# Two more PSUM banks for the last two channel-tile projections of a group, in an eight-core state-space layer on Trainium2

## The chip, the cores and the metric

The kernel runs on the 8 cores of one Trainium2 chip, each on its own share of the work, with no exchange between them. The metric is the device time in microseconds (us) of the slowest core. Each core has TensorE (PE in the profile, matmuls, with weight loads shown as PEld), VectorE (DVE), ScalarE (ACT), GpSimd (POOL) and SyncE (SP, which here only issues transfers). The engines run independent instruction streams and meet only at semaphores. TensorE writes its results to PSUM, eight banks of 128 x 512 float32; VectorE and ScalarE read them there.

## The reference

A Mamba-like layer on x of shape (2, 512, 512), then a dense layer with low-rank additions; both are followed by a residual sum and a layer norm. Cut to what matters here:

```python
h = rmsnorm(x) * norm_w
proj = h @ in_proj_w.T                       # gate (8192), hBC (8192 + 1024 + 1024), dt (128)
hBC = silu(causal_conv(hBC, conv_w, conv_b)) # 4 taps along the sequence
hid, B, C = split(hBC)                       # 8 groups of 16 heads of 64; one B, one C per group
y = scan(hid * dt, A * dt, B, C) + D * hid   # chunked: a part within 128 tokens, a part from the past
y = group_rmsnorm(y * silu(gate)) * gnorm_w
x = layernorm(x + x + y @ out_proj_w.T)
x = layernorm(x + x @ kernel + bias + low_rank(x))
```

Every core computes one chunk of 128 tokens of the output, and needs the conv and the B and hidden channels for the whole window of 512 tokens up to there.

## The kernel before, in words

Float32 products are made of three fp32r matmuls each (high x high, high x low, low x high; `split3`, L318 to L320). For that every weight tile exists twice: ScalarE rounds the loaded tile to its high half (`split_tile`, L570, `wch`) and GpSimd subtracts that from the raw tile to get the low half (`tile_lo`, L1040, `wcl`). The semaphore `wc_lo` counts finished low halves. Gate weights go the same way (L577 and L1047) and output weights too (L586 and L1052).

The main loop runs over `NG` = 8 groups `g` and, in each, `NT` = 10 slots `t`, one channel tile of 128 channels each: tile 0 is B, tile 1 is C, tiles 2 to 9 are hidden channels. `LAST` is group 7. All four compute engines have this loop written out by hand, each in its own order, and each engine executes strictly in that order. For one tile the work goes

1. TensorE: `project(m)` with m = 1 + 10 g + t, 12 matmuls of 512 columns (132 for tile 1) into one PSUM bank, `bank[m % 2]`;
2. ScalarE: `conv_last`, the conv's last tap and its bias, from the bank to SBUF (L600);
3. VectorE: `conv_rest`, the three other taps, each reading the bank again (L787), the last one counted in `taps`;
4. ScalarE: `conv_silu` (L615), counted in `silu`;
5. TensorE: `turn_hidden`, four transposes into bank 2 or 3 (L363), two slots later; VectorE: `take_hidden` (L802) takes them out.

A projection may overwrite its bank only when the conv of the tile two before it is done: `pe.wait_ge(taps, m - 2)`.

Around that, in every group: two `gate_half` (slots 4 and 5, banks 7 and 6), which ScalarE takes out as silu(gate) (counted in `sgd_b`, `sgd_a`); the decay matrix (VectorE's `log_decay`, L819, at slots 5 and 6, over `dec`; ScalarE's abs and exp; VectorE's `times_cb`, L826, at slot 9); and, for the group before, `own_part`: `within` (L403, bank 6 at slot 0, bank 7 at slot 3), `from_past` (L391), `turn_y` (L416, bank 6 at slot 3, bank 7 at slot 6), its evacuation by `y_hi` (ScalarE) and `y_lo` (VectorE, L859, counted in `ylo`), and `project_out` (bank 5, at slots 6 and 8 and at slots 0 and 1 of the next group). Banks 6 and 7 so hold nothing between the gate's evacuation or `y_lo` of slot 6 and `within` of the next group.

TensorE's order at a group's end is: project tile 8, transpose tile 6, `project_out` (6 matmuls), project tile 9, transpose tile 7, `from_past`; then, in the next group, project tile 0, `project_out`, transpose tile 8, `within` half 0, project tile 1. VectorE's is: taps of tile 6, take tile 4, `y_lo`, `log_decay` half 1, taps of tile 7, take tile 5, taps of tile 8, take tile 6, `times_cb` twice, taps of tile 9. GpSimd's is: low half of a gate weight, low half of tile 9, low half of an output weight, then tile 0 of the next group, and on.

Of the kernel before, what the change touches and what calls it, by code (L numbers as in the profile page):

```python
# [29 lines left out]
P = 128  # L30
NCORES = 8
NB, SEQ, D = 2, 512, 512
# [8 lines left out]
NT = CT + 2  # L41
# [9 lines left out]
HIST = TAPS  # L51
NRAW, NW = 4, 3
NCV = 4
# [20 lines left out]
def build(nc, x, live, lora_gate, norm_w, w_tiles, w_gate, conv_tab, dt_bias, a_log, d_skip, w_out,  # L74
          ffn_w, ffn_b, lora_a, lora_b, lora_as, lora_bs, ident, causal, rank_sel, cs_scr, out):
    with ExitStack() as ctx:
# [148 lines left out]
        def out_bank(g):  # L225
            return bank[1] if g == LAST else bank[5]

        def tab(g, col, n=1):
            return ctab[:, g * CVC + col:g * CVC + col + n]

# [84 lines left out]
        def _(pe):  # L315
# [5 lines left out]

            def project(m):

                t = (m - 1) % NT
                cols = slice(OWN - HIST, SEQ) if m > 0 and t == 1 else slice(0, SEQ)
                pe.wait_ge(wc_lo, m + 1)
                if m == 2:
                    pe.wait_ge(s_relu, 1)
                elif m > 2:
                    pe.wait_ge(taps, m - 2)  # L330
                o = bank[m % 2][:, 0:cols.stop - cols.start]
                for k in range(KD):
                    if m == 0:
                        pe.wait_ge(s_hTl, k + 1)
                    ins = split3(o, wch[:, m % NW, k, :], wcl[:, m % NW, k, :],
                                 hTh[:, k, cols], hTl[:, k, cols], k == 0, k == KD - 1)
                ins.then_inc(proj, 1)
# [57 lines left out]
            def within(g, h):  # L395

                pe.wait_ge(mm, 2 * g + h + 1)
                pe.wait_ge(hcs, 2 * g + h + 1)
                pe.wait_ge((sgd_a, sgd_b)[h], g + 1)
                need(pe, ylo, 2 * g - 1 + h)  # L400
                for j in range(HH):
                    k = h * HH + j
                    ins = nc.tensor.matmul(bank[6 + h][:, j * HD:(j + 1) * HD],  # L403
                                           dec[:, k * P:(k + 1) * P], hc[:, k * HD:(k + 1) * HD],
                                           start=True, stop=True)
                ins.then_inc(ydiag, 1)
# [156 lines left out]
        def _(act):  # L563
# [24 lines left out]
            def conv_last(n):  # L588

                g, t = divmod(n, NT)  # L590
                act.wait_ge(proj, n + 2)
                if n >= NCV:
                    g0, t0 = divmod(n - NCV, NT)
                    if t0 > 1:
                        act.wait_ge(turn, g0 * NTURN + t0)
                    else:
                        act.wait_ge(silu, n - NCV + 1)
                w = t * (TAPS + 1)
                n_out, skip = (P, HIST) if t == 1 else (SEQ, 0)
                nc.scalar.activation(conv[:, n % NCV, 0:n_out], bank[(n + 1) % 2][:, skip:skip + n_out],  # L600
                                     ACT.Identity, scale=tab(g, w + TAPS - 1), bias=tab(g, w + TAPS)
                                     ).then_inc(tap3, 1)

# [170 lines left out]
        def _(dve):  # L774
            V = nc.vector

            def conv_rest(n):
# [3 lines left out]
                dve.wait_ge(tap3, n + 1)  # L781
                for s, done in ((1, tap2), (2, tap1), (3, taps)):
                    if t == 1:
                        o, i = conv[:, n % NCV, 0:P], bank[(n + 1) % 2][:, HIST - s:HIST - s + P]
                    else:
                        o, i = conv[:, n % NCV, s:SEQ], bank[(n + 1) % 2][:, 0:SEQ - s]
                    V.scalar_tensor_tensor(out=o, in0=i, scalar=tab(g, w + TAPS - 1 - s), in1=o,  # L787
                                           op0=ALU.mult, op1=ALU.add).then_inc(done, 1)
                    if s < 3:
                        dve.wait_ge(done, n + 1)  # L790
# [449 lines left out]
```

## Time and profile before

| | |
|---|---|
| median of 3 runs | 486.75 us (486.5 to 488.39) |
| the profiled execution | 488.08 us, span of its slowest core (core 2) 486.0 us |
| spans of the eight cores | 478.8 to 486.0 us |
| busy share of the span | TensorE 92%, VectorE 74%, GpSimd 73%, ScalarE 63% |
| transfers | 68.96 MB, 142 GB/s mean |

The span runs from a core's first to its last instruction; the execution's own time is 2.1 us longer. Times of rows are microseconds from the start of the span, and the first number of a timeline row is its start, the second its length (of several instructions if it ends in a count above x1). Matmuls overlap in the pipeline: a 512-column matmul is shown 0.39 us long, while the next one starts 0.23 us after it. The brackets at the end of a timeline row give the idle time before it and what ended it.

### The profile page before, as it was taken

The page shows a single profiled execution, that of the slowest core. Times are in us where ns is not written, and L with a number is a line of the kernel's source. Part 1 is how long each engine was busy: PE and PEld are TensorE (multiplying, and loading weights), DVE is VectorE, ACT ScalarE, POOL GpSimd, SP SyncE. Part 2 cuts the span into 40 slices and gives each one's busy share as a digit, 9 for nine tenths or more (in the row PEclk, how much of TensorE's full clock was granted, in tenths as well). Part 3 has the DMA queues.
Part 4 walks back from the last instruction along what each step waited for, and adds up shares of the span by engine and source line. Part 5 has one row for each costly group of instructions (what it writes and reads, how often), then busy time and mean ns, then how long its engine had stood idle before and what let it go on. Part 6 is the DMA issues. An engine that isn't in the chain of part 4 may idle for free.

```text
span 486.0 us, 6552 instructions; the slowest of 8 cores (478.8 to 486.0 us)
## 1 busy us (share of the span) xinstructions
PE 447.9 (92%) x2150; PEld 351.6 (72%) x2150; DVE 358.0 (74%) x511; ACT 305.7 (63%) x501; POOL 356.6 (73%) x246
## 2 busy tenths in 40 slices
PE   2878998999999999999999989999999989989873
PEld 2646775888687877788687868787778868778551
DVE  2498657856986689758976698668975897697763
ACT  4536376747856588657955686658865795667230
POOL 6474276775998679966996789866996699697741
PEclk9988998998999999999999999999999999999999
DMA  8953705254443533453455454372346345321220
GB/s 217 310 168 93 239 23 177 106 189 156 146 113 126 215 114 119 146 216 131 130 153 174 134 172 121 80 263 95 134 151 217 129 131 152 132 86 52 80 64 22
DMA packets 24592, 68.96 MB, mean 142 GB/s; under 512 B 3216, under 2 KB 3744, under 8 KB 23152
## 3 DMA queue, kind: packets, MB, share of 16 engines
q1 hardware_dynamic: 24144, 67.95, 42.7%
q10 hardware_dynamic: 288, 0.52, 0.4%
q8 instruction: 17, 0.28, 0.2%
q0 software_dynamic: 128, 0.09, 0.2%
q14 instruction: 15, 0.12, 0.1%
HBM read 68.22 MB, written 0.33 MB: 141 GB/s over the span
## 4 chain that ended last, share of the span: by engine, by line
PE 72%; DVE 15%; ACT 6%; issue 4%; DMA 1%; POOL 1%; POOLq 0%; SPq 0%; ACTq 0%; DVEq 0%
PE bank L318 17%; PE bank L320 17%; PE bank L319 17%; PE bank L391 8%; PE bank L403 5%; DVE dec L819 4%; PE bank L363 4%; DVE conv L787 3%; DVE sg L926 2%; DVE ygl L859 2%; ACT ygh L651 2%; PE bank L354 1%; DMA sg<-x 1%; ACT dec L636 1%; PE bank L416 1%
## 5 line engine op out<-in xcount | busy, mean ns | idle before, releaser
L787 DVE SCALAR_TENSOR_TENSOR conv<-bank,ctab,conv 128x511 f32<-128x511 f32 (+3 forms) x240 | 169.7, 707 | 67.8 <-ACT conv L600 62.1
L318 PE MATMUL bank<-hTh,wch 128*128 128x512 f32 (+1 forms) x324 | 133.7, 413 | 13.2 <-DVE conv L787 9.5
L1040 POOL TENSOR_TENSOR wcl<-rawc,wch 128x512 fp32r<-128x512 f32 x81 | 112.8, 1394 | 41.5 <-ACT wch L570 41.3
L320 PE MATMUL bank<-hTh,wcl 128*128 128x512 f32 (+1 forms) x324 | 126.9, 392 | 0.0
L319 PE MATMUL bank<-hTl,wch 128*128 128x512 f32 (+1 forms) x324 | 126.4, 390 | 0.0
L600 ACT ACTIVATE conv<-bank,ctab 128x512 f32<-128x512 f32 x80 | 59.7, 746 | 77.5 <-PE bank L320 77.0
L1047 POOL TENSOR_TENSOR wgl<-rawg,wgh 128x1024 fp32r<-128x1024 f32 x32 | 80.6, 2518 | 25.5 <-ACT wgh L577 25.5
L1052 POOL TENSOR_TENSOR wol<-rawo,woh 128x1024 fp32r<-128x1024 f32 x30 | 75.7, 2522 | 18.3 <-ACT woh L586 18.3
L318 PEld LDWEIGHTS bank<-hTh,wch 128*128 128x128 f32 x324 | 63.5, 196 | 30.5 <-issue 17.4
L320 PEld LDWEIGHTS bank<-hTh,wcl 128*128 128x128 f32 x324 | 63.5, 196 | 13.1
L319 PEld LDWEIGHTS bank<-hTl,wch 128*128 128x128 f32 x324 | 63.7, 197 | 12.7 <-issue 1.7
L570 ACT CAST wch<-rawc 128x512 fp32r<-128x512 f32 x81 | 49.4, 609 | 1.2 <-DMA rawc<-w_tiles 1.2
L802 DVE TENSOR_TENSOR hd<-bank,tmq 128x512 f32<-128x512 f32 x64 | 43.6, 681 | 2.2 <-PE bank L363 2.2
L391 PE MATMUL bank<-hd,gpast 128*128 128x512 f32 x96 | 44.3, 598 | 0.0
L615 ACT ACTIVATE conv<-conv 128x512 f32<-128x512 f32 x64 | 40.3, 630 | 2.0 <-DVE conv L787 2.0
L363 PE MATMUL bank<-id_sb,conv 128*128 128x128 f32 x256 | 39.0, 276 | 0.0
L363 PEld LDWEIGHTS bank<-id_sb,conv 128*128 128x128 f32 x256 | 31.8, 142 | 7.5
L651 ACT ACTIVATE ygh<-bank,ctab 128x128 fp32r<-128x128 f32 x64 | 18.2, 366 | 26.8 <-PE bank L416 26.8
L577 ACT CAST wgh<-rawg 128x1024 fp32r<-128x1024 f32 x32 | 33.3, 1039 | 2.8 <-DMA rawg<-w_gate 2.8
L819 DVE TENSOR_TENSOR dec<-dec,tmq 128x1024 f32<-128x1024 f32 x16 | 33.8, 2114 | 0.0
L403 PEld LDWEIGHTS bank<-hc,dec 128*128 128x128 f32 x256 | 30.4, 192 | 3.4 <-issue 3.4
L826 DVE TENSOR_TENSOR dec<-dec,cbm 128x1024 f32<-128x1024 f32 x15 | 27.7, 1884 | 4.8 <-ACT dec L631 4.8
(133 smaller groups left out, 669.6 us busy)
## 6 DMA issues: line engine op xcount, KB each, us to landing
rawc<-w_tiles SPq DMA_DIRECT2D x81, 256.0 KB, 3.2
rawg<-w_gate SPq DMA_DIRECT2D x32, 512.0 KB, 4.3
rawo<-w_out SPq DMA_DIRECT2D x32, 512.0 KB, 3.5
dec<-cs_scr SPq DMA_DIRECT2D x8, 1024.0 KB, 7.5
dec<-lora_a SPq DMA_DIRECT2D x1, 1024.0 KB, 9.9
ysv<-lora_b SPq DMA_DIRECT2D x1, 1024.0 KB, 14.5
weff<-ffn_w SPq DMA_DIRECT2D x1, 1024.0 KB, 14.0
sg<-x ACTq DMA_DIRECT2D x2, 256.0 KB, 5.8
```

Of the source, the lines that this page charges most:

```text
L318: nc.tensor.matmul(out_, wh, xh, start=first, stop=False)
L319: nc.tensor.matmul(out_, wh, xl, start=False, stop=False)
L320: return nc.tensor.matmul(out_, wl, xh, start=False, stop=last)
L363: ins = nc.tensor.transpose(o[:, c * P:(c + 1) * P], conv[:, n % NCV, c * P:(c + 1) * P], id_sb[:, :])
L391: ins = nc.tensor.matmul(bank[4 + h][:, :], gpast[:, c * P:(c + 1) * P], hd[:, c, hs(h)], start=(c == 0), stop=(c == PRE - 1))
L403: ins = nc.tensor.matmul(bank[6 + h][:, j * HD:(j + 1) * HD], dec[:, k * P:(k + 1) * P], hc[:, k * HD:(k + 1) * HD], start=True, stop=True)
L600: nc.scalar.activation(conv[:, n % NCV, 0:n_out], bank[(n + 1) % 2][:, skip:skip + n_out], ACT.Identity, scale=tab(g, w + TAPS - 1), bias= ...
L787: V.scalar_tensor_tensor(out=o, in0=i, scalar=tab(g, w + TAPS - 1 - s), in1=o, op0=ALU.mult, op1=ALU.add).then_inc(done, 1)
L819: V.tensor_tensor(o, o, tmq[:, F_CS, k:k + HH].unsqueeze(2).to_broadcast([P, HH, P]), ALU.subtract).then_inc(dm, 1)
L1040: G.tensor_tensor(wcl[:, m % NW].rearrange("p k n -> p (k n)"), rawc[:, m % NRAW, :], wch[:, m % NW].rearrange("p k n -> p (k n)").bitcast ...
L1047: G.tensor_tensor(wgl[:, k, :], rawg[:, q % 2, :], wgh[:, k, :].bitcast(F32), ALU.subtract).then_inc(wg_lo, 1)
L1052: G.tensor_tensor(out_weights(wol, wcl, wgl, q), rawo[:, q % 2, :], out_weights(woh, wch, wgh, q).bitcast(F32), ALU.subtract).then_inc(wo_ ...
```

## The change

Projections of tiles 8 and 9 of groups 0 to 6 go to banks 6 and 7; all others stay in the alternating pair. The waits are rewritten to match: tile 8 waits for the gate's first half to have been taken out of bank 6, tile 9 for the second half and for `y_lo` of bank 7; tiles 0 and 1 of the next group wait for the conv of tiles 6 and 7; and `within`, which writes banks 6 and 7 again, waits for the conv of tile 8 or 9. Reads of the conv follow the bank. No work is added or removed, and the order on each engine is as before.

```diff
+        def proj_bank(m):
+
+            g, t = divmod(m - 1, NT)
+            if m > 0 and t > NT - 3 and g < LAST:
+                return bank[6 + t - (NT - 2)]
+            return bank[m % 2]
...
             def project(m):
 
-                t = (m - 1) % NT
+                g, t = divmod(m - 1, NT)
                 cols = slice(OWN - HIST, SEQ) if m > 0 and t == 1 else slice(0, SEQ)
                 pe.wait_ge(wc_lo, m + 1)
                 if m == 2:
                     pe.wait_ge(s_relu, 1)
+                elif g < LAST and t == NT - 2:
+                    pe.wait_ge(sgd_a, g + 1)
+                elif g < LAST and t == NT - 1:
+                    pe.wait_ge(sgd_b, g + 1)
+                    need(pe, ylo, 2 * g)
+                elif g > 0 and t < 2:
+                    pe.wait_ge(taps, m - 4)
                 elif m > 2:
                     pe.wait_ge(taps, m - 2)
-                o = bank[m % 2][:, 0:cols.stop - cols.start]
+                o = proj_bank(m)[:, 0:cols.stop - cols.start]
...
                 need(pe, ylo, 2 * g - 1 + h)
+                if g < LAST:
+                    pe.wait_ge(taps, (g + 1) * NT - 1 + h)
                 for j in range(HH):
...
-                nc.scalar.activation(conv[:, n % NCV, 0:n_out], bank[(n + 1) % 2][:, skip:skip + n_out],
+                nc.scalar.activation(conv[:, n % NCV, 0:n_out], proj_bank(n + 1)[:, skip:skip + n_out],
...
-                        o, i = conv[:, n % NCV, s:SEQ], bank[(n + 1) % 2][:, 0:SEQ - s]
+                        o, i = conv[:, n % NCV, s:SEQ], proj_bank(n + 1)[:, 0:SEQ - s]
```

What stands in the instruction streams, at three places of the turn from one group to the next. Line numbers of the changed kernel are 7 to 16 higher. First TensorE, the end of `project_out` at slot 8 (bank 5) and the start of the projection of tile 9, before:

```order
L319 MATMUL bank5<-wol,ygh 128x512
L320 MATMUL bank5<-woh,ygl 128x512
L318 MATMUL bank5<-woh,ygh 128x512
L319 MATMUL bank5<-wol,ygh 128x512
L320 MATMUL bank5<-woh,ygl 128x512
L318 MATMUL bank0<-hTh,wch 128x512 [waits taps,wc_lo]
L319 MATMUL bank0<-hTl,wch 128x512
L320 MATMUL bank0<-hTh,wcl 128x512
```

and of the change:

```order
L326 MATMUL bank5<-wol,ygh 128x512
L327 MATMUL bank5<-woh,ygl 128x512
L325 MATMUL bank5<-woh,ygh 128x512
L326 MATMUL bank5<-wol,ygh 128x512
L327 MATMUL bank5<-woh,ygl 128x512
L325 MATMUL bank7<-hTh,wch 128x512 [waits ylo,sgd_b,wc_lo]
L326 MATMUL bank7<-hTl,wch 128x512
L327 MATMUL bank7<-hTh,wcl 128x512
```

The projection goes to bank 7 in place of bank 0, and its first matmul waits for `ylo` and `sgd_b` in place of `taps`; the wait for the low half of the weight (`wc_lo`) stays. Second VectorE, taps of tile 8, take-out of tile 6, `times_cb` twice, taps of tile 9, take-out of tile 7, before:

```order
L787 SCALAR_TENSOR_TENSOR conv<-bank1,ctab,conv 128x511 [waits tap3]
L787 SCALAR_TENSOR_TENSOR conv<-bank1,ctab,conv 128x510 [waits tap2]
L787 SCALAR_TENSOR_TENSOR conv<-bank1,ctab,conv 128x509 [waits tap1]
L802 TENSOR_TENSOR hd<-bank3,tmq 128x4x128 [waits dhs,yoff,turn]
L826 TENSOR_TENSOR dec<-dec,cbm 128x1024 [waits cbd,dex] x2
L787 SCALAR_TENSOR_TENSOR conv<-bank0,ctab,conv 128x511 [waits tap3]
L787 SCALAR_TENSOR_TENSOR conv<-bank0,ctab,conv 128x510 [waits tap2]
L787 SCALAR_TENSOR_TENSOR conv<-bank0,ctab,conv 128x509 [waits tap1]
L802 TENSOR_TENSOR hd<-bank2,tmq 128x4x128 [waits dhs,yoff,turn]
```

and of the change:

```order
L803 SCALAR_TENSOR_TENSOR conv<-bank6,ctab,conv 128x511 [waits tap3]
L803 SCALAR_TENSOR_TENSOR conv<-bank6,ctab,conv 128x510 [waits tap2]
L803 SCALAR_TENSOR_TENSOR conv<-bank6,ctab,conv 128x509 [waits tap1]
L818 TENSOR_TENSOR hd<-bank3,tmq 128x4x128 [waits dhs,yoff,turn]
L842 TENSOR_TENSOR dec<-dec,cbm 128x1024 [waits cbd,dex] x2
L803 SCALAR_TENSOR_TENSOR conv<-bank7,ctab,conv 128x511 [waits tap3]
L803 SCALAR_TENSOR_TENSOR conv<-bank7,ctab,conv 128x510 [waits tap2]
L803 SCALAR_TENSOR_TENSOR conv<-bank7,ctab,conv 128x509 [waits tap1]
L818 TENSOR_TENSOR hd<-bank2,tmq 128x4x128 [waits dhs,yoff,turn]
```

Only the banks that the taps read have moved, from 1 and 0 to 6 and 7. Third TensorE, the transposes of tile 8, `within` half 0 (bank 6) and the start of the projection of tile 1, in slots 0 and 1 of the next group, before:

```order
L363 MATMUL bank3<-id_sb,conv 128x128 [waits silu,hev]
L363 MATMUL bank3<-id_sb,conv 128x128 x3
L403 MATMUL bank6<-hc,dec 128x64 [waits sgd_a,ylo,hcs,mm]
L403 MATMUL bank6<-hc,dec 128x64 x7
L318 MATMUL bank0<-hTh,wch 128x132 [waits taps,wc_lo]
```

and of the change:

```order
L377 MATMUL bank3<-id_sb,conv 128x128 [waits silu,hev]
L377 MATMUL bank3<-id_sb,conv 128x128 x3
L419 MATMUL bank6<-hc,dec 128x64 [waits ylo,sgd_a,taps,hcs,mm]
L419 MATMUL bank6<-hc,dec 128x64 x7
L325 MATMUL bank0<-hTh,wch 128x132 [waits taps,wc_lo]
```

`within` has one wait more, for `taps`, behind transposes that wait for `silu` of the same tile.

## Rows read from the trace of the kernel before

**Rows 1.** Page: the span, and busy time by engine.
```profile
span 486.0 us, 6552 instructions; the slowest of 8 cores (478.8 to 486.0 us)
...
PE 447.9 (92%) x2150; PEld 351.6 (72%) x2150; DVE 358.0 (74%) x511; ACT 305.7 (63%) x501; POOL 356.6 (73%) x246
```

**Rows 2.** View of all cores: span and mean granted TensorE clock.
```profile
core 0: 485.4 us, clock 0.976
...
core 2: 486.0 us, clock 0.973
```

**Rows 3.** Waits of TensorE, core 2, then core 0: us, times, longest us.
```profile
PE bank L318 <- DVE conv L787: 9.5, 8, 2.5
...
PE bank L318 <- DVE conv L787: 11.0, 8, 2.4
```

**Rows 4.** Timeline of TensorE, core 2: starts that waited (idle before, releaser).
```profile
127.52 0.47 PE L318 MATMUL bank<-hTh,wch 128*128 128x512 f32 x1 [1.01 <-DVE conv L787]
...
180.93 0.47 PE L318 MATMUL bank<-hTh,wch 128*128 128x512 f32 x1 [0.76 <-DVE conv L787]
...
232.58 0.40 PE L320 MATMUL bank<-woh,ygl 128*128 128x512 f32 x1
233.74 0.47 PE L318 MATMUL bank<-hTh,wch 128*128 128x512 f32 x1 [0.77 <-DVE conv L787]
...
284.58 0.40 PE L320 MATMUL bank<-woh,ygl 128*128 128x512 f32 x1
286.27 0.47 PE L318 MATMUL bank<-hTh,wch 128*128 128x512 f32 x1 [1.29 <-DVE conv L787]
286.58 0.39 PE L319 MATMUL bank<-hTl,wch 128*128 128x512 f32 x1
...
339.37 0.47 PE L318 MATMUL bank<-hTh,wch 128*128 128x512 f32 x1 [1.00 <-DVE conv L787]
...
391.88 0.47 PE L318 MATMUL bank<-hTh,wch 128*128 128x512 f32 x1 [1.29 <-DVE conv L787]
```

**Rows 5.** Timeline of GpSimd, core 2, around the starts of rows 4.
```profile
124.01 2.30 POOL L1040 TENSOR_TENSOR wcl<-rawc,wch 128x512 fp32r<-128x512 f32 x1
...
280.41 2.41 POOL L1047 TENSOR_TENSOR wgl<-rawg,wgh 128x1024 fp32r<-128x1024 f32 x1 [2.36 <-ACT wgh L577]
282.77 2.28 POOL L1040 TENSOR_TENSOR wcl<-rawc,wch 128x512 fp32r<-128x512 f32 x1
286.00 2.40 POOL L1052 TENSOR_TENSOR wol<-rawo,woh 128x1024 fp32r<-128x1024 f32 x1 [0.94 <-ACT woh L586]
...
301.81 1.30 POOL L1040 TENSOR_TENSOR wcl<-rawc,wch 128x512 fp32r<-128x512 f32 x1
...
388.38 2.30 POOL L1040 TENSOR_TENSOR wcl<-rawc,wch 128x512 fp32r<-128x512 f32 x1
```

**Rows 6.** Timeline of VectorE, core 2, the same stretch.
```profile
273.29 1.22 DVE L819 TENSOR_TENSOR dec<-dec,tmq 128x1024 f32<-128x1024 f32 x1
...
280.47 3.42 DVE L819 TENSOR_TENSOR dec<-dec,tmq 128x1024 f32<-128x1024 f32 x1
283.82 2.30 DVE L787 SCALAR_TENSOR_TENSOR conv<-bank,ctab,conv 128x511 f32<-128x511 f32 x3
```

**Rows 7.** Chain of work, core 2: a weight tile of GpSimd releases TensorE.
```profile
73.69 1.24 POOL wcl L1040
...
74.97 0.78 PE bank L318
```

**Rows 8.** Timeline of TensorE, core 2, behind the start at 286.27.
```profile
296.25 0.60 PE L363 MATMUL bank<-id_sb,conv 128*128 128x128 f32 x4
...
304.35 0.39 PE L318 MATMUL bank<-hTh,wch 128*128 128x512 f32 x1
```

**Rows 9.** Timeline of ScalarE, core 2, the same stretch.
```profile
293.44 0.63 ACT L615 ACTIVATE conv<-conv 128x512 f32<-128x512 f32 x1
```

**Rows 10.** One stretch of TensorE, core 2: us, busy, granted clock, DMA.
```profile
220.00:225.00 5.00, 5.00 (x25) 0.83 0.43 160
```

More of the change, by code:

```diff
@@ L783, in conv_rest @@
                     if t == 1:
-                        o, i = conv[:, n % NCV, 0:P], bank[(n + 1) % 2][:, HIST - s:HIST - s + P]
+                        o, i = conv[:, n % NCV, 0:P], proj_bank(n + 1)[:, HIST - s:HIST - s + P]
                     else:
-                        o, i = conv[:, n % NCV, s:SEQ], bank[(n + 1) % 2][:, 0:SEQ - s]
+                        o, i = conv[:, n % NCV, s:SEQ], proj_bank(n + 1)[:, 0:SEQ - s]
                     V.scalar_tensor_tensor(out=o, in0=i, scalar=tab(g, w + TAPS - 1 - s), in1=o,
```

## The prediction, made before the changed kernel ran

> **What bounds the kernel now.** I began with the page: on the slowest core TensorE is busy 447.9 us of the span of 486.0 [rows 1], and no other engine comes near that. So an edit helps only if it takes idle time or work from TensorE, and the idle time that can be taken is small. The waits of TensorE say which: on core 2 it waits 9.5 us for the conv's taps on VectorE, in 8 waits [rows 3]. The timeline places them. Six of the eight are at the same point, the first matmul of the projection of tile 9 in groups 1 to 6: 1.01, 0.76, 0.77, 1.29, 1.00 and 1.29 us, 6.12 together [rows 4]. The other 3.4 us lie in the start-up, where nothing changes. No other wait for the conv is in the main loop, so the loosened waits of tiles 8, 0 and 1 buy nothing by themselves: TensorE never stood there.
>
> All cores run the same chain. Core 0 is 0.6 us shorter than core 2 [rows 2], and the slower of the two sets the time.
>
> **Why it waits there.** Tile 9 goes into the bank of tile 7, whose taps VectorE begins only at 283.82 and ends at 286.12, after a subtraction of the decays that took 3.42 us [rows 6]. TensorE starts at 286.27 [rows 4]. With bank 7 that wait is gone; what is left is `sgd_b`, `ylo` and `wc_lo`. The gate and `y_lo` come on VectorE and ScalarE ahead of that same subtraction, which starts at 280.47, so they are no bound. The low half of the weight is one.
>
> **The sum, per group.** Two limits stand against each other.
>
> Limit 1, TensorE itself. Its last matmul before the wait starts at 284.58 and the next at 286.27; two matmuls in a row start 0.23 us apart, so the start can come 286.27 - 284.58 - 0.23 = 1.46 us earlier. The first matmul behind a pause takes 0.31 us to the next start (286.27 to 286.58), 0.08 more than 0.23, so 1.54 is the most. For the group at 233.74 it is 233.74 - 232.58 - 0.23 + 0.08 = 1.01 [rows 4]. In general it is the idle time plus 0.17 plus 0.08: 1.26, 1.01, 1.01, 1.54, 1.25, 1.53 us for the six.
>
> Limit 2, GpSimd. The low half of tile 9's weight starts at 282.77, takes 2.28 and is done at 285.05 [rows 5]. From the end of such a tile to the matmul that waited for it the chain shows 0.04 us: 73.69 + 1.24 = 74.93, then 74.97 [rows 7]. So the start can come at 285.09, 1.18 us earlier. The six groups give 1.16 to 1.18: first 127.52 - (124.01 + 2.30 + 0.04) = 1.17, last 391.88 - (388.38 + 2.30 + 0.04) = 1.16 [rows 4, 5].
>
> The smaller counts: 1.17 + 1.01 + 1.01 + 1.18 + 1.17 + 1.16 = **6.7 us** on core 2. On a core whose groups all wait 1.29, limit 2 gives 7.0 us; core 0 then ends at 478.4 and core 2 at 479.3, so core 2 stays the slowest.
>
> Why is that tile late? It follows a gate tile of 2.41 us that began at 280.41, and takes 2.28 us where the same operation takes 1.30 at 301.81 [rows 5]; the subtraction of the decays began 0.06 us after the gate tile and took 3.42 us where its twin half took 1.22 at 273.29 [rows 6]. Each seems to sit out the other. The Trainium skill ("SBUF — State Buffer", Who interferes with whom) says that a VectorE instruction with two SBUF inputs and a GpSimd instruction that reads SBUF exclude each other, the one issued first going first. By that rule the sum stays as it is while the gate tile goes first; if VectorE came first, the taps would be early, but the weight tile would still end only some 0.2 us later than now, and the sum would be about 1 us smaller. The trace agrees: 3.42 is the gate tile's 2.35 us left plus some 1.1, and 283.89 plus about 1.2 is the weight tile's end.
>
> **Is it given back later?** The question is what else is anchored outside TensorE between this point and the next group's.
> - ScalarE's silu of tile 8 ends at 293.44 + 0.63 = 294.07 [rows 9]; the transposes that need it start at 296.25 [rows 8] and would start at 295.07. 1.0 us left.
> - GpSimd works through from 286.00, released by ScalarE, to the low half of tile 3's weight, done at 301.81 + 1.30 = 303.11 [rows 5]. Its projection starts at 304.35 [rows 8] and could move by 304.35 - 303.11 - 0.04 = 1.20 us. That is 0.02 more than limit 2: just enough, and it caps any gain at 1.2 per group whatever limit 2 does.
> - Behind that the engines wait for TensorE again, so the rest moves with it.
>
> **Added waits.** `within` waits for taps in 14 places, the projection of tile 9 for one signal more in 7. All come long before: the transposes ahead of `within` already waited for the silu of tile 8. I price them at nothing. If each broke the overlap as a pause does, 21 x 0.08 = 1.7 us would go. Other banks for the same reads: nothing, the instructions are the same.
>
> **Against the measured time.** The profiled execution took 488.08 us with a span of 486.0; minus 6.7 it would be 481.4. It lies 1.3 us above the median of the three runs, 486.75, from which I count: **480.1 us**.
>
> **Rivals.** 0.5% of 486.75, 2.4 us, is about what a measurement can tell from no change.
>
> *As above* (0.66): the wait passes from VectorE's taps to GpSimd's tile; gain 5.5 to 7.7. With the 0.15 us that lies between the taps' end (286.12) and TensorE's start in place of 0.04, four groups lose 0.11 each and the sum is 6.3.
>
> *Only TensorE limits* (0.04): GpSimd's tile is done earlier than its row says, and tile 3's too. Up to 6 x 1.54 = 9.2 us, on the cores without a lowered clock: 477.5 us. Against it: two rows of GpSimd would both have to be wrong.
>
> *Given back in part or in full* (0.24). The gap of 0.02 us at tile 3 is the weak point. Each 0.5 us by which GpSimd comes later there costs 3 us over six groups. For it: 17 us without a pause on GpSimd, in which its instructions meet VectorE's at new offsets. Against it: VectorE's two-input work in that stretch, `times_cb`, is by the program released by ScalarE, not by TensorE, so those meetings stay. A gain of 2.4 to 5.5, 481.3 to 484.3 us, gets 0.14; under 2.4, 484.3 to 486.7, gets 0.10, which includes that the change does nothing because another wait stood right behind the one removed.
>
> *Slower* (0.06): the clock. Core 2's granted clock was 0.83 from 220 to 225 [rows 10], which costs TensorE about 5 x 0.17 = 0.85 us and goes with the short wait of 0.77 at 233.74 behind it. If TensorE without its only pause drew more such drops, the gain of 6.7 would be gone at eight more of them, and eleven make it 2.4 us slower. Against it: core 0 ran the same program and waited 11.0 us in 8 waits [rows 3], which less the 3.4 of the start-up is 1.27 for each of the six, so nothing slowed its TensorE ahead of them. I take it for the likeliest way to the other side, and unlikely.
>
> **Numbers.** Faster by over 0.5%: 0.66 + 0.04 + 0.14 = 0.84. Within 0.5%: 0.10 and a small part of the last, 0.11. Slower by over 0.5%: 0.05. The range goes down to the bound without GpSimd, 477.5, and up to a gain of 2.75, 484.0; it leaves out what is under that gain, some 0.17. The likeliest case alone spans 479.1 to 481.3.
>
> **What would show it.** In the changed profile TensorE's waits for the conv fall from 9.5 to about 3.4 us in 2 waits; in their place come short ones, 0.1 to 0.3 us, for GpSimd's low halves at tile 9. Between two projections of tile 9 on a core with full clock there are 1.2 us less. The start of tile 3 follows its weight tile at once. I am wrong if tile 3's projection, or the transposes of tile 8, now have idle time ahead of them of the order of 1 us, or if the granted clock of several cores is lower.

## The result, and the profile after: 0.55% slower

The changed kernel takes 489.13 us in the median (485.88 to 501.63, 21 runs), the kernel before on the same chips 486.59 us (483.54 to 488.39, 21 runs). The ratio is 1.0055, with a 95% interval of 1.0036 to 1.0074. The forecast was 480.1 us and the range ended at 484.0. Ratios leave out the clearly slower executions of a kernel; in the runs `yield`, `banks_only`, `after_late` and `before_early` below, cores 2, 3, 6 and 7 held a lower granted clock whatever ran, and in `self_three`, `self_one` and `pause_late` cores 6 and 7 did, so there I read counts and the spans of the other, undisturbed cores.

First the page of the profiled execution (487.58 us), to be held against [rows 1]:

```profile
span 485.8 us, 6554 instructions; the slowest of 8 cores (474.4 to 485.8 us)
...
PE 448.4 (92%) x2150; PEld 349.7 (72%) x2150; DVE 371.2 (76%) x511; ACT 305.0 (63%) x501; POOL 356.9 (73%) x246
```

VectorE does the same 511 instructions and is busy 371.2 us instead of 358.0. The cores, which were within 7.2 us of each other, now differ by 11.4; this is the view that answers to [rows 2]:

```profile
core 0: 474.4 us, clock 0.982
core 1: 482.9 us, clock 0.984
core 2: 475.6 us, clock 0.988
...
core 4: 484.0 us, clock 0.978
...
core 7: 485.8 us, clock 0.974
```

Cores 0 and 2 are 11.0 and 10.4 us shorter, more than the 7.0 and 6.7 of the forecast, and core 7 is 6.2 us longer. Part of each is the start-up, which differs from core to core in before too: the first product described below starts there between 90.0 and 95.2 us. On core 0 it comes 3.3 us earlier than it did, on core 7 4.3 later. TensorE's waits on core 0, then on core 7, answer to [rows 3]:

```profile
PE bank L325 <- DVE conv L803: 3.4, 2, 2.8
...
PE bank L432 <- DVE ysv L869: 6.4, 4, 2.7
PE bank L325 <- DVE conv L803: 3.6, 2, 2.7
```

The wait for the conv fell from 9.5 and 11.0 us in 8 waits to the 3.3 to 3.6 us of the start-up, in 2 waits, on every core. On core 7 a new wait stands beside it: `turn_y` (L432) for `ysv`, VectorE's product of y with the gate (`apply_gate`, half 0, slot 2). The timeline of VectorE, core 7, shows that product:

```profile
195.81 2.32 DVE L803 SCALAR_TENSOR_TENSOR conv<-bank,ctab,conv 128x511 f32<-128x511 f32 x3 [1.33 <-ACT conv L616]
198.04 7.53 DVE L869 TENSOR_TENSOR ysv<-ysv,sg 128x512 f32<-128x512 f32 x1
205.50 2.31 DVE L803 SCALAR_TENSOR_TENSOR conv<-bank,ctab,conv 128x511 f32<-128x511 f32 x3
```

It takes 7.53 us. On core 0 the same instruction, at the same point of the same group, takes 1.70:

```profile
195.01 1.70 DVE L869 TENSOR_TENSOR ysv<-ysv,sg 128x512 f32<-128x512 f32 x1
```

GpSimd on core 7, in the same stretch, says what it sat out:

```profile
196.91 1.05 POOL L1092 TENSOR_TENSOR ysv<-hd,tmq 128x512 f32<-128x512 f32 x1
197.91 1.28 POOL L1056 TENSOR_TENSOR wcl<-rawc,wch 128x512 fp32r<-128x512 f32 x1
199.15 2.36 POOL L1063 TENSOR_TENSOR wgl<-rawg,wgh 128x1024 fp32r<-128x1024 f32 x1
201.47 1.26 POOL L1056 TENSOR_TENSOR wcl<-rawc,wch 128x512 fp32r<-128x512 f32 x1
202.69 2.34 POOL L1063 TENSOR_TENSOR wgl<-rawg,wgh 128x1024 fp32r<-128x1024 f32 x1
```

The product is issued 0.13 us into a low half. It does not run when that ends at 199.19. It waits until GpSimd's fourth low half in a row ends at 205.03, and then takes the 0.5 us it needs: GpSimd has passed it over three times. TensorE, core 7, stands still for it and comes back at half speed:

```profile
205.63 1.12 PE L432 MATMUL bank<-id_sb,ysv 128*128 128x128 f32 x4 [2.66 <-DVE ysv L869]
206.40 0.78 PE L325 MATMUL bank<-hTh,wch 128*128 128x512 f32 x1
206.97 0.63 PE L326 MATMUL bank<-hTl,wch 128*128 128x512 f32 x1
...
212.32 0.39 PE L326 MATMUL bank<-wgl,hTh 128*128 128x512 f32 x1
```

The stretches of 5 us (length, busy time and count of PE, PEld, DVE, ACT, POOL, granted clock, DMA share, GB/s) show the clock:

```profile
205.00:210.00 5.00, 4.37 (x13) 3.60 (x14) 4.56 (x10) 2.23 (x7) 0.03 (x1) 0.50 0.95 303
210.00:215.00 5.00, 5.00 (x22) 4.03 (x21) 2.26 (x4) 1.82 (x3) 1.30 (x1) 0.84 0.16 66
```

The granted clock is 0.50 behind the idle time, the 1.2 GHz level, and a matmul of 512 columns is shown 0.63 us long instead of 0.39. The clock does not fall at every such stop. Of the eleven in this execution (2.60 to 2.68 us each) nine have a mean granted clock of 0.50 to 0.72 in the 5 us behind them; the two of core 3, one of 2.60 us that ends at 354.92 and one of 2.67 us, have 1.00.

Of the 48 products of half 0 that lie in groups 1 to 6 of the eight cores, 11 were passed over like this and took 7.52 to 7.58 us; the other 37 took 1.65 to 1.73. In the kernel before all 48 took 0.99 to 1.05 us. What it costs can be read from the time between the first and the last such product of a core, six groups apart: 315.4 us on six cores of before; 309.0 on core 0 after, with none passed over; 313.3, 317.8 and 322.2 us on cores 5, 1 and 4 with one, two and three. So the change saves 6.4 us in six groups, and on these cores each product passed over costs about 4.4. Where the clock stayed at 1.00 it costs less: core 3 has 311.8 us with one inside the stretch, 2.8 more than core 0, and its second comes last. The slowest core, 7, has two and a late start, core 4 three.

The mean core gains all the same. Averaged over all cores and all 21 executions, the span of the changed kernel is 480.1 us, where that of before is 481.5 in the nine executions beside `yield_again`, and 481.2 and 481.8 beside `tile9_yield` and `one_less`. But the metric is the slowest of eight cores, and an event that hits one product in four makes that one slower.

### The profile page after: what moved, and what is told of

It reads as the page before. It is cut to its first block, busy times and chain, and to the rows that moved or that the text cites. A ratio compares the mean times of both kernels' runs of the same rounds, so it can differ in the third digit from the quotient of the medians.

```text
span 485.8 us, 6554 instructions; the slowest of 8 cores (474.4 to 485.8 us)
## 1 busy us (share of the span) xinstructions
PE 448.4 (92%) x2150; PEld 349.7 (72%) x2150; DVE 371.2 (76%) x511; ACT 305.0 (63%) x501; POOL 356.9 (73%) x246
## 4 chain that ended last, share of the span: by engine, by line
PE 54%; POOL 17%; DVE 14%; issue 9%; ACT 3%; DMA 1%; POOLq 0%; DVEq 0%; ACTq 0%
PE bank L325 12%; PE bank L327 12%; PE bank L326 11%; PE bank L405 7%; POOL wol L1068 7%; POOL wcl L1056 6%; PE bank L419 4%; DVE conv L803 4%; DVE ysv L869 4%; POOL wgl L1063 3%; PE bank L377 3%; DVE sg L942 2%; DMA sg<-x 1%; ACT conv L616 1%; PE bank L432 1%
```

## The experiments

"The product" is from here on VectorE's product of half 0 with the gate. It is "long" when GpSimd passes it over. Counts are out of those 48 in the profiled execution. That the product is issued while GpSimd runs a low half I call their meeting, and "at 0.13" means 0.13 us after that low half began.

**A wait that hands VectorE its turn.** Theory: the long product is the whole loss. GpSimd waits for it before its second low half. The kernel ran on two chips.

```diff
+                    if g > 0 and t == 2:
+                        pool.wait_ge(ygs, 2 * g - 1)
                     if g > 0 and t in GATE_SPLIT:
                         gate_lo(
```

> The changed kernel, with one wait more on GpSimd: at slot 2 it waits for VectorE's gate product of half 0 (ygs) before the low half of the gate weight. Theory A (the changed kernel loses its gain because this product, which has two SBUF inputs, now begins 0.1 to 0.2 us after a GpSimd instruction and in some groups gets its turn only when GpSimd pauses, after 7.5 us): the wait gives it its turn after one instruction, no product takes over 2 us, no transpose of y waits 2.7 us for it, and six groups of 51.5 us in place of 52.5 give about 6.2 us under before: 480 to 481 us. Theory B (the banks or the added waits cost): same as the changed kernel, about 489. Theory C (TensorE without its pause draws a lower clock by itself): also about 489, with lowered clocks in mid-kernel but no long product.

Measured: 496.2 us in the median (488.24 to 500.02, 6 runs), before there 499.37. Cores 2, 3, 6 and 7 set these times. No product is long; in the profiled execution the undisturbed cores 0, 1, 4 and 5 took 472.4 to 477.3.

> After, with GpSimd waiting for VectorE's product of half 0 before its second low half of the gate weight in slot 2. On a chip whose cores hold their clock: no product over 2 us, no TensorE wait for it, each core 8 to 10 us shorter than in before (as core 0 of the run after), so that the slowest core comes to 478 to 481 where before has 486 to 487, a ratio of 0.982 to 0.988. If the half clock behind the stall had another origin than the stall, or the cores differ for another reason, the ratio stays at 1.00 to 1.01.

Measured: 478.56 us (477.80 to 478.77, 5 runs) against 486.48, ratio 0.9835, interval 0.9816 to 0.9853. None of 48 long, and in all five executions every core lies between 472.3 and 476.8. This kernel beats both. TensorE, on its slowest core, waits for the conv in the start-up only, and for `ysv` nowhere in groups 1 to 6. GpSimd, core 7, shows what the wait does:

```profile
194.40 1.28 POOL L1056 TENSOR_TENSOR wcl<-rawc,wch 128x512 fp32r<-128x512 f32 x1
196.31 2.37 POOL L1063 TENSOR_TENSOR wgl<-rawg,wgh 128x1024 fp32r<-128x1024 f32 x1 [0.63 <-DVE ysv L869]
```

GpSimd stands still for 0.63 us, and VectorE is spared the 5.8 us of a long product. The control puts the same wait into the kernel before:

> Before, with GpSimd's wait for the product in slot 2 alone. No product is passed over in before, so the wait has nothing to mend: it costs GpSimd up to 0.2 us where the product (1.0 us from 0.83 into a low half of 1.29 us) ends behind the low half, and that is hidden. Same time, ratio 0.998 to 1.002. If the wait helped by itself (an easier meeting of the two engines), the ratio would be under 0.995, and the gain of the repaired kernel would not be that of the banks.

Measured: ratio 1.0013 (0.9988 to 1.0038), none long. The gain of the repaired kernel is that of the banks.

**Which part of the change gains.** Tile 9 alone goes to bank 7, with its waits to match and the same wait of GpSimd.

```diff
-            if m > 0 and t > NT - 3 and g < LAST:
+            if m > 0 and t == NT - 1 and g < LAST:
```

> Only tile 9's projection goes to its new bank (tile 8 stays in the alternating pair, and so do the waits of tiles 0 and 1 as before), with the same wait of GpSimd for the product in slot 2. By the prediction's reading, TensorE never waited at tiles 8, 0 and 1, so this is worth as much as both: 478 to 479, a ratio of 0.982 to 0.986 to before. If tile 8's bank mattered too (tile 8 shares its old bank with tile 6, and tile 0 with tile 8), some of the gain is missing: 480 or more.

Measured: 479.38 us against 486.24, ratio 0.986 (0.9838 to 0.9881); between first and last product 308.9 to 309.2 us on all cores, as with both tiles. Tile 8's bank is worth nothing that these runs could show.

**The banks with the old waits.** Every projection waits again for the taps of the tile two before.

```diff
+                if m > 2:
+                    pe.wait_ge(taps, m - 2)
                 o = proj_bank(m)[:, 0:cols.stop - cols.start]
```

> The changed kernel's banks and added waits, but every projection still waits for the taps of the tile two before it, as before. Theory A: the timing of before returns, with it the offset of the product to GpSimd's instruction (0.8 us), so no long product and the time of before, 486 to 487 us. Theory B (reads from banks 6 and 7 or the added waits cost): about 489 or more, since the gain is gone and the cost stays.

Measured: ratio 0.9992 (0.9941 to 1.0042), none long. On cores 0, 1, 4 and 5 the time from first to last product is 315.3 to 315.4 us, as in before. The banks and the added waits cost nothing. With the banks and waits but without the time that TensorE gains there are no long products.

**Is it the place in the low half?** Theory A was that the product loses because it now comes 0.13 us into the low half, where it came at 0.83. `after_late` brings it back to 0.8 by letting VectorE fill 640 columns of a scratch buffer first; `before_early` brings before to 0.25 by an extra addition of 256 columns on GpSimd.

```diff
                 if slot == 2:
+                    V.memset(pad[:, :], 0.0)
                     apply_gate(g, 0)
```

> The changed kernel, with a VectorE memset of 640 columns (an estimate of 0.7 us from 0.165 us for 128 columns) ahead of the gate product of half 0, so that the product begins about 0.8 us after GpSimd's instruction again, as in the kernel before. Theory A: no product over 2 us, 480 to 482 us. Theories B and C: about 489. If the long products stay at this offset, then it is not the offset that decides.

Measured: 10 of 48 long, 6.9 us each, though at 0.8; ratio 1.0006 (0.9932 to 1.0081). In 12 of the 48, all on disturbed cores, the product came so early that it went first (0.63 us), so it is 10 of 36 meetings.

> The kernel before, banks and waits untouched, with one extra GpSimd addition of 256 columns (an estimate of 0.6 us from 1.3 us for 512) after its addition of the two parts of y, half 0, so that its run of four instructions starts later and the product begins some 0.2 us after one of them. Theory A: products of 7.5 us appear in some groups here too, with the wait of the transposes and the lowered clock behind it, and the time rises above that of before, 489 to 496 us. Theory B and C: the time of before within 0.3%, since TensorE keeps its pause and the banks are the old ones.

Measured: none of 48 long, 1.56 to 1.61 us, though at 0.21 to 0.27. The ratio is 0.9927 (0.9855 to 0.9999), but on cores 0, 1, 4 and 5 first and last product lie 315.8 us apart, where before has 315.4, so nothing is gained there. Theory A falls, from both sides.

What did set the two groups apart was GpSimd's run ahead of the meeting. In before it idles 0.42 us for VectorE's sum of half 0 (`ys`), three instructions ahead of the low half that the product meets. GpSimd and VectorE, core 0 of before:

```profile
196.25 1.30 POOL L1082 TENSOR_TENSOR ysv<-ysv 128x512 f32<-128x512 f32 x1 [0.42 <-DVE ysv L832]
...
199.50 1.29 POOL L1040 TENSOR_TENSOR wcl<-rawc,wch 128x512 fp32r<-128x512 f32 x1
...
200.33 1.01 DVE L853 TENSOR_TENSOR ysv<-ysv,sg 128x512 f32<-128x512 f32 x1
```

After, that idle time is gone, here on core 0:

```profile
190.35 1.32 POOL L1056 TENSOR_TENSOR wcl<-rawc,wch 128x512 fp32r<-128x512 f32 x1
191.60 1.32 POOL L1098 TENSOR_TENSOR ysv<-ysv 128x512 f32<-128x512 f32 x1
```

GpSimd there waits for no other engine for 20.3 us and 15 instructions, from 174.55 to 194.85; two of them wait 0.08 us each for the one before. Theory B: that unbroken run.

**Make the run in the kernel before.** An addition of 256 columns fills the idle time; no bank changes.

```diff
                 if slot == 1:
+                    need(pool, s_pad, g)
+                    G.tensor_tensor(pad[:, 256:512], pad[:, 0:256], pad[:, 0:256], ALU.add).then_inc(s_pad, 1)
                     add_parts(g, 0)
```

> Before, none of the banks changed: GpSimd gets one scratch addition of 256 columns (about 0.6 us) ahead of the addition of half 0's parts, which fills its pause of 0.42 us there; its run ahead of the product with the gate then is 15 or more instructions long instead of 3, and the product meets the low half at 0.6 to 0.7 us instead of 0.83. If the unbroken run is the cause: some of the 48 products (about one in four on cores at full clock) take about 7 us, TensorE then waits 2 to 3 us for them and the cores with one are 4 to 5 us longer for each. If it is the place in the low half, or something that the new banks bring: all 48 take 1.0 to 1.3 us and the time stays within 1 us of before.

Measured: 12 of 48 long, on every core at least one, 491.05 us in one execution against 486.48 (485.37 to 487.66, 9 runs). GpSimd on core 3, where the idle time was:

```profile
195.30 1.31 POOL L1042 TENSOR_TENSOR wcl<-rawc,wch 128x512 fp32r<-128x512 f32 x1
196.56 0.62 POOL L1106 TENSOR_TENSOR pad<-pad 128x256 f32<-128x256 f32 x1
197.13 1.30 POOL L1084 TENSOR_TENSOR ysv<-ysv 128x512 f32<-128x512 f32 x1
```

and VectorE there:

```profile
201.10 6.95 DVE L855 TENSOR_TENSOR ysv<-ysv,sg 128x512 f32<-128x512 f32 x1
```

So 0.6 us of work on an engine that is busy 73% of the time brings the long products with the old banks. The time from first to last product is 317.6 to 323.3 us for one or two of them, where before has 315.4.

**Put a pause back.** GpSimd waits for tile 2's projection, and VectorE fills 350 columns (640 in `pause_late`) ahead of the product, to keep the meeting.

```diff
                 if slot == 1:
+                    pool.wait_ge(proj, (g + 1) * NT + 4)
                     add_parts(g, 0)
```

> After, with two additions: GpSimd waits for the projection of tile 2 before it adds the parts of half 0, which on core 0 of the run after puts a pause of about 0.4 us (191.60 to 192.0) four instructions ahead of the product with the gate, and VectorE fills a scratch buffer of 350 columns (about 0.4 us) ahead of that product, so that it meets GpSimd's low half at about the same 0.1 to 0.3 us as before. If an unbroken run of GpSimd is what lets the product be passed over: none of the 48 products of groups 1 to 6 takes over 2 us. If what counts is that the next GpSimd instruction's input is ready early (the high half of the gate weight would now be ready about 0.85 us ahead, where it was 0.45), or the place in the low half alone: about a quarter still take about 7 us. The time itself is not the question here: with the lock gone the slowest core should come to 478 to 483 on an undisturbed chip.

> As the kernel with the pause, but VectorE fills 640 columns ahead of the product, not 350, so that it comes about 0.4 us into the low half. In the first one the product came first in all 48 places (0.63 us each), so that nobody could pass it over, and the pause was not tested by itself. If the pause, four instructions ahead, is what counts: each of the 48 sits out the rest of the low half only, about 1.4 us. If it was the place: some take about 7 us, as 10 of 33 did with the same 640 columns and no pause.

Measured: none long in either, 478.39 us for the first against 486.48. But both times each product took 0.63 us: it came first and could not be passed over. That is a remedy, and no test of the pause. The smallest pause is a wait of GpSimd for its own last instruction:

```diff
                     add_parts(g, 0)
+                    pool.wait_ge(z2, 2 * g + 1)
```

> After, with one wait added on GpSimd: behind the addition of half 0's parts, three instructions ahead of the low half that the product meets, it waits for that addition itself. In the scan such a wait left a gap of under 0.1 us and counted as a pause. Nothing else moves: the product meets the low half at 0.1 to 0.2 us and takes about 1.7 us where it is not passed over. If a pause close ahead is what keeps GpSimd from passing the product over: none of the 48 is over 2 us, 478 to 479, ratio 0.982 to 0.986. If it is not (the longer pauses of the other kernels helped in another way): 4 to 14 of 48 take about 7.5 us, ratio 0.995 to 1.01.

Measured: none of 48 long. In five executions the undisturbed cores 0 to 5 took 472.0 to 476.7 us. GpSimd on core 0:

```profile
191.90 1.29 POOL L1098 TENSOR_TENSOR ysv<-ysv 128x512 f32<-128x512 f32 x1
193.27 1.04 POOL L1086 TENSOR_TENSOR hc<-hd,tmq 128x512 f32<-128x512 f32 x1
194.27 1.04 POOL L1092 TENSOR_TENSOR ysv<-hd,tmq 128x512 f32<-128x512 f32 x1
195.28 1.27 POOL L1056 TENSOR_TENSOR wcl<-rawc,wch 128x512 fp32r<-128x512 f32 x1
```

and VectorE there:

```profile
195.29 1.81 DVE L869 TENSOR_TENSOR ysv<-ysv,sg 128x512 f32<-128x512 f32 x1
```

The start after the wait is 1.37 us behind the one before, where it was 1.25 without it: 0.12 us. The product still meets the low half and loses to it, and 1.81 is what is left of it plus the product. On cores 0 to 5 that was so in 33 of 36 places. The wait also moves the meeting, on these cores from about 0.13 to 0.02, so the place is not held fixed; but products were passed over at 0.13, at 0.7 (`before_run`) and at 0.8 (`after_late`) alike. The medians, 493.04 us against 498.04, are set by cores 6 and 7; cores 0 to 5 took 474.9 us on average, where before there has 481.5.

> The same wait directly ahead of the low half that the product meets (for the instruction just before it). By the pause: none of 48 over 2 us, 478 to 479 us. As in the scan's case with the wait at that place, the product may come first and take 0.63 us, the low half then 1.9. By the rival: as after, 485 to 490 us.

Measured: none of 48 long; most products took 0.68 us and did not wait at all.

**The two engines alone.** Four kernels without the computation (their output is zeros), in which GpSimd subtracts back to back and VectorE multiplies once, after a given number of GpSimd's instructions. Where nothing else is said, GpSimd has five more to do when the product is issued, with the one that it has just begun.

> Leaves out the whole computation (the output is zeros): GpSimd subtracts back to back, 512 and 1024 columns in turn, from two inputs in SBUF; after its 1st, 3rd, 8th or 15th instruction since a pause VectorE fills 128 or 640 columns and then multiplies two 128x512 inputs, while GpSimd has five or more instructions left; 8 cases, 6 times each, on 8 cores. If the length of GpSimd's unbroken run decides by itself: after 1 and 3 all products take 1 to 2 us, after 8 or 15 a part of them (say a fifth) last until GpSimd's run ends, 6 to 8 us. If it is only a draw at each meeting, the share of long ones is the same in all cases. If it takes the other engines' traffic too, none is long in any case.

Measured: after 1, 3 and 8 instructions of GpSimd none of 288 products was long; after 15 all 96 were, 8.1 and 8.6 us.

> As the first scan (no computation, the output is zeros), with the length of GpSimd's run before the product finer: 10, 12, 14, 15, 16, 17, 18 or 20 subtractions of 512 columns (1.24 us each in the trace so far: 12 to 25 us) and 5, 7, 8, 9 or 10 of 1024 columns (2.3 us each: 12 to 23 us), five more of the kind behind the product; and a run of 20 with 2 or 12 more. In the first scan 8 instructions (14.3 us) gave none and 15 (27 us) gave all. If it is the time since GpSimd's last pause: both sizes turn at the same time, near the 20.3 us at which one in four was passed over in the kernel, so at 16 or 17 short ones and at 9 long ones. If it is the number of instructions: the short ones turn between 9 and 15 and none of the long ones up to 8 does. The passed-over product lasts until GpSimd's run ends in either case: about 2.5 us with 2 more, 15 us with 12 more.

Measured, of 32 each: 512 columns, 10 and 12 instructions none, 14 five, 15 and more all; 1024 columns, up to 10 instructions (23 us) none. So it is no matter of time. VectorE after 14 instructions, then after 15:

```profile
63.26 1.59 DVE L119 TENSOR_TENSOR yv<-yv,sg 128x512 f32<-128x512 f32 x1
...
88.35 6.47 DVE L119 TENSOR_TENSOR yv<-yv,sg 128x512 f32<-128x512 f32 x1
```

With 2 more instructions in place of 5 the product took 2.81 us, with 12 more 15.01: here it waits for the end of the run, however long that is.

> As the scans before (no computation, the output is zeros), now with GpSimd's run shaped as the kernel's between its last pause and the product: 15 instructions of 1024, 512 and 1 columns in the kernel's order, and 512, 1024, 512, 1024 columns behind the product; once as they are, once with the kernel's two waits of GpSimd for its own instruction just before (at its 6th and 7th), and with 14 and 16 instructions in place of 15. And runs of 20 of 512 columns with one such wait for its own previous instruction after 4, 8, 12, 16, 19 or 20 of them. The second scan had the turn at 14 (5 of 32 long) to 15 instructions (all), with any length of time. If the number of instructions since a pause is all that counts and a wait for its own previous instruction is no pause: 15 and 16 are long in all cases with and without such a wait, 14 in some, and all runs of 20 are long. If a wait for its own previous instruction is a pause too: the kernel's shape with it (9 instructions behind it) is never long, runs of 20 with it after the 4th are long (16 behind it), after the 8th and later never; then the one in four of the kernel needs more than the number. A third way, that the number counts waits and instructions as one stream: the turn moves by one or two with each wait added.

Measured, of 32 each: the kernel's 15 instructions without a wait for their own kind all long, 16 too, 14 two; with those waits none. Runs of 20: with the wait behind the 4th all long, behind the 8th or later none. So a wait for its own last instruction counts as a pause. By that the kernel, with 9 instructions since, should never be hit.

> As the scans before (no computation, the output is zeros). The third scan showed that GpSimd's wait for its own instruction just before counts as a pause, so that in the kernel only 9 instructions (the last that waited so, and 8 more) lie ahead of the product, where the scan wants 14 or 15. What the scan's instructions lack is a second wait: 5 of the kernel's 8 wait for two semaphores. If a second wait counts like an instruction (9 + 5 = 14): runs of 512 columns with two satisfied waits each turn at 7 (14 counted: some) and 8 (16: all), 6 never; runs with no wait at all turn at 14 and 15 as those with one did; and the kernel's shape with its waits is long in some of the 40, with one wait fewer in none, with one wait more in all. If only instructions count: runs with two waits are never long up to 10, the kernel's shape neither, and the one in four of the kernel has yet another cause.

Measured, of 40 each: two waits per instruction never long, up to 10; no waits 14 none, 15 and 16 all; the kernel's shape never.

**One wait less, one wait more, in the kernel.**

```diff
             def add_parts(g, h):
-                pool.wait_ge(zos, 2 * g + h + 1)
+                if h:
+                    pool.wait_ge(zos, 2 * g + h + 1)
```

> After, with one wait taken from GpSimd's addition of half 0's parts: the one for the scaling across, which VectorE does ahead of the sum that GpSimd still waits for, so nothing is left unordered. If second waits count, GpSimd is at 13 instead of 14 at the product: no product over 2 us on any core, 478 to 479, ratio 0.982 to 0.986. If they don't: 8 to 14 of the 48 products take about 7.5 us and the time is that of after, ratio 1.00 to 1.01.

> After, with one wait more ahead of the same addition, for taps that VectorE finished some 10 us before, so that it holds up nothing. If second waits count, GpSimd is at 15 at the product and every one of the 48 products takes about 7.5 us; each costs its group 4.4 to 5.5 us (as the 11 of after did), and six of them make every core 26 to 33 us longer than 474 to 476: 502 to 511 us. If they don't: as after, 485 to 490.

Measured: 9 and 4 of 48 long; 487.11 us against 487.30 for the first (ratio 0.9997, 0.9953 to 1.0041), 485.3 us in one execution of the second. Counting waits as instructions is wrong. One of the 4 took 3.99 us and not 7.5: GpSimd let it in after the second low half and did the other two behind it, so a product that was passed over once need not wait for the end of the run.

**What stays open.** The two engines show the effect by themselves, and in the kernel it goes with GpSimd's unbroken run: 46 of 240 in the five kernels with one (after, `after_late`, `one_less`, `one_more`, `before_run`), 0 of 192 in the four in which GpSimd idles close ahead of the meeting (before, `banks_only`, `before_early`, `before_yield`), and 0 of 48 after the smallest pause (`self_three`). What makes it 4 to 12 of 48 there, and not none or all as in the scans, is not found.

## Why the prediction was wrong

- **What bounds the kernel, and why TensorE waits at tile 9**: right. The wait for the taps is gone on every core, and tile 8's part of the change, with its waits, buys nothing (`tile9_yield`).
- **The sum, 1.01 to 1.18 per group**: mechanism right. On a core at full clock, where it gave 1.17, the gain is 1.05 to 1.07. GpSimd's low half is the new limit, as the chain of core 0 after shows:

```profile
274.31 2.26 POOL wcl L1056
276.57 0.04 issue
276.62 0.50 PE bank L325
```

  The timeline of TensorE, core 0, shows the starts there and at tile 3:

```profile
276.10 0.40 PE L327 MATMUL bank<-woh,ygl 128*128 128x512 f32 x1
276.62 0.50 PE L325 MATMUL bank<-hTh,wch 128*128 128x512 f32 x1
276.95 0.39 PE L326 MATMUL bank<-hTl,wch 128*128 128x512 f32 x1
...
294.50 0.39 PE L327 MATMUL bank<-hTh,wcl 128*128 128x512 f32 x1
294.72 0.45 PE L325 MATMUL bank<-hTh,wch 128*128 128x512 f32 x1
295.01 0.39 PE L326 MATMUL bank<-hTl,wch 128*128 128x512 f32 x1
```

  The projection of tile 9 starts 276.62 - 276.10 = 0.52 us behind the last matmul, where it was 1.69 [rows 4]: 1.17 gained. Its first matmul takes 0.33 to the next start and not 0.31. At tile 3 the first takes 0.29 and not 0.22, since GpSimd's low half only just comes: the gap of 0.02 us that I had called just enough. 1.17 - 0.02 - 0.07 = 1.08, six times 6.5, and 315.4 - 309.0 is 6.4. The repaired kernel gains 7.9 in the median, but the mean core gains these 6.4: 475.1 us over its 40 spans against 481.5 over the 72 of before beside it. The other 1.5 are in how far the slowest of eight stands above the mean, 1.5 us in the repaired kernel and 3.2 in before. In the profiled execution of before, cores 2 and 3 needed 318.0 and 316.7 us for the six groups; no core of the repaired one needs over 309.1.
- **Added waits, other banks, at nothing**: right (`banks_only`).
- **"Is it given back later?"**: the step that failed. I listed what is anchored outside TensorE, and among the meetings of VectorE and GpSimd I looked only at `times_cb`: "those meetings stay". `apply_gate`, the product of slot 2, also has two inputs in SBUF, and its meeting does not stay. TensorE and VectorE come 1.05 us earlier in a group, but GpSimd has only the 0.41 us to give that it idled ahead of the addition of half 0's parts (303.11, where the low half of [rows 5] ends, to 303.52); for the rest it now lags. So the meeting moves from 0.83 to about 0.2 us by this working, and to 0.07 to 0.19 measured, and GpSimd's run has no pause left. The move could have been worked out from the rows. That it would matter could not: none of the 48 products of before was passed over. I had seen the run, as the "17 us without a pause on GpSimd", and took it for a reason why meetings would shift, not for something that changes what a meeting costs.
- **The price of a lost meeting**: in the row of 280.47 [rows 6] VectorE sits out the rest of one instruction. The Trainium skill ("SBUF — State Buffer", Summary: rules for kernel authors) says that of a VectorE instruction with two SBUF inputs and a GpSimd instruction that reads SBUF the second to issue blocks fully until the first finishes. By that a product issued 0.13 us into a low half takes some 1.7 us, and 37 of 48 do. The other 11 sat out four instructions and took 7.52 to 7.58 us. There the measurement decides.
- **Rivals**: none had this. *Slower: the clock* (0.06) had the right sign and a lowered clock, but as a cause by itself, without the long products; to that extent the right sign would have been luck. Here the lowered clock follows the stop of TensorE, and in the repaired kernel both are gone. It is part of the price: from one product to the next a group takes 51.5 us without a stop, 54.3 with a stop and a clock of 1.00 behind it (core 3, the stop at 354.92), 55.6 to 56.0 with 0.66 to 0.72 and 57.1 with 0.50 (core 7, 198.04 to 255.1).

Of what I said would show me wrong, idle time of 1 us ahead of tile 3 or tile 8's transposes did not come, and the mean granted clocks are 0.974 to 0.988 where they were 0.970 to 0.988. The idle time came at `turn_y`, which I had not named.

## What to carry to other kernels

When a change takes idle time from one engine, list every pair of two-input VectorE instruction and GpSimd instruction in the cycle, and ask for each whether its offset and GpSimd's last pause ahead of it stay; idle time that costs nothing can be what keeps a meeting harmless. Compare the spans of all cores first: when eight equal programs come apart by steps, here of 3 to 6 us, look for a chance event, a row that is long on some cores and short on others. A metric that takes the slowest of eight cores pays for it even where the mean core gains. If it is a product that GpSimd passes over, a wait of GpSimd for that product, or for its own last instruction a few ahead, removed it here for 0.1 to 0.6 us of GpSimd.

## What the runs showed of the hardware

- A VectorE instruction with two inputs in SBUF, issued while GpSimd runs one, can be passed over. With both engines alone it then waited for all that GpSimd had left: 2.81, 6.47 and 15.01 us with 2, 5 and 12 instructions of 512 columns, the running one included, where 1.59 is the time if it is let in after the first. In the kernel it waited for four (7.5 us) and once for two (3.99 us, `one_more`).
- With both engines alone, and instructions of one wait or none, it turns at 14 to 15 of them since GpSimd last stood still: 14 gave 0 of 40 to 5 of 32 long, 15 gave all. Time does not matter (10 instructions in 23 us: never). Idle time for another engine (0.20 us between the runs of the scans) and for its own last instruction (0.12 us in `self_three`) both reset it. In the full kernel 4 to 12 of 48 were passed over, at counts where the scans had none.
- TensorE's granted clock fell to 0.50 around a stop of 2.66 us on core 7, and stayed at 1.00 at one of 2.60 us on core 3 of the same execution; of eleven such stops nine had a lowered clock behind them.
